# A gated delta-rule layer with two expert layers: the triangular inverse and the recurrence in one program block, ordered by semaphores

## The edit

The bodies of the first block become plain functions (`inverse_sync`, `inverse_vector`, `inverse_gpsimd`, `inverse_tensor`, `inverse_scalar`), otherwise as they were. Each engine calls its function at the start of its part of the second block. The barrier between the two is gone. Three new semaphores (`d_ri`, `a_ri`, `p_ek`) count the writes of `RI` by VectorE and ScalarE and those of `EK` by GpSimd, and TensorE waits for them ahead of the recurrence. SyncE issues all 12 fill transfers one after the other.

```diff
+            d_ri = sem("b_dri")
+            a_ri = sem("b_ari")
+            p_ek = sem("b_pek")
...
-            with nc.Block() as block:
...
-                @block.vector
-                def _(dve):
+            def inverse_vector(dve):
...
-                        dve.tensor_scalar(grp(RI, g)[0:H, :, H:P], quad(bank[4 + g][0:H, 0:4 * H]), -1.0, None, ALU.mult)
+                    dve.tensor_scalar(grp(RI, g)[0:H, :, H:P], quad(bank[4 + g][0:H, 0:4 * H]), -1.0, None,
+                                      ALU.mult).then_inc(d_ri, 1)
...
-                        pool.tensor_tensor(grp(EK, g), kv(g, 0), last_col(dec[:, 1, 4 * g:4 * g + 4], P), ALU.mult)
+                    pool.tensor_tensor(grp(EK, g), kv(g, 0), last_col(dec[:, 1, 4 * g:4 * g + 4], P),
+                                       ALU.mult).then_inc(p_ek, 1)
...
-                        act.activation(grp(RI, g)[H:P, :, H:P], grp(RB, g)[H:P, :, :], ACT.Copy)
+                    act.activation(grp(RI, g)[H:P, :, H:P], grp(RB, g)[H:P, :, :], ACT.Copy).then_inc(a_ri, 1)
...
                 @block.sync
                 def _(sp):
+                    inverse_sync(sp)
                     fill_rows(sp, fills[FIRST_FILLS:])
 
                 @block.tensor
                 def _(pe):
+                    inverse_tensor(pe)
+
+                    def inverted(g):
+                        pe.wait_ge(d_ri, g + 1)
+                        pe.wait_ge(a_ri, g + 1)
+
...
+                    inverted(0)
                     update(0)
+                    inverted(1)
                     zt(1)
+                    inverted(CHUNKS - 1)
+                    pe.wait_ge(p_ek, CHUNKS)
                     for g in range(CHUNKS):
...
                 def _(act):
+                    inverse_scalar(act)
+
...
                 def _(pool):
+                    inverse_gpsimd(pool)
...
                 def _(dve):
+                    inverse_vector(dve)
+
```

More of the change, by code:

```diff
@@ L534, in build @@
             a_r = sem("b_ar")
+            d_ri = sem("b_dri")
+            a_ri = sem("b_ari")
+            p_ek = sem("b_pek")
             KTb = s2("KTb", [P, 4, P])
             kbTb = s2("kbTb", [P, 4, P])
-            with nc.Block() as block:
[L539 to L551, removed]
-                @block.vector
-                def _(dve):
-                    for g in range(CHUNKS):
[L557 to L561, removed]
-                    for g in range(CHUNKS):
[L563 to L570, removed]
-                        if g:
[L573 to L592, removed]
@@ new lines, in grp, with col, kv, inverse_sync @@
+            def grp(t, g):
+                return t[:, 4 * g:4 * g + 4, :]
+            def col(t, g):
+                return last_col(t[:, 4 * g:4 * g + 4], P)
+            def kv(g, c):
+                return kvqg[:, 4 * g:4 * g + 4, c, :]
+            def inverse_sync(sp):
+                sp.wait_ge(s_fillz, 2)
+                fill_rows(sp, fills[:FIRST_FILLS])
+            def inverse_vector(dve):
+                for g in range(CHUNKS):
+                    dve.tensor_tensor(kv(g, 0), kv(g, 0), col(rn, g), ALU.mult).then_inc(d_kn, 1)
+                    dve.wait_ge(d_kn, g + 1)
+                    dve.tensor_tensor(grp(kb, g), kv(g, 0), col(beta, g), ALU.mult).then_inc(d_kb, 1)
+                    dve.tensor_tensor(kv(g, 1), kv(g, 1), col(beta, g), ALU.mult).then_inc(d_kb, 1)
+                dve.tensor_tensor(bd[:, :], beta[:, :], dec[:, 0, :], ALU.mult).then_inc(d_kn, 1)
+                for g in range(CHUNKS):
+                    dve.wait_ge(q_tr, 5 * g + 3)
+                    dve.tensor_copy(grp(QT, g), quad(bank[2][:, :])).then_inc(d_ev, 1)
+                    dve.wait_ge(q_tr, 5 * g + 5)
+                    dve.tensor_copy(grp(gateT, g), quad(bank[4][:, :])).then_inc(d_ev, 1)
+                    dve.wait_ge(q_at, g + 1)
+                    dve.wait_ge(p_dt, g + 1)
+                    dve.tensor_tensor(grp(AT, g), quad(bank[6][:, :]), grp(DT, g), ALU.mult).then_inc(d_at, 1)
+                    dve.wait_ge(d_at, g + 1)
+                    if g:
+                        dve.wait_ge(d_r0, g)
+                    dve.tensor_tensor(t_a[:, :, :], grp(AT, g), mid_col(C[:, PAIRS, :], 4), ALU.mult).then_inc(d_c, 1)
+                    dve.wait_ge(d_c, g + 1)
+                    for h in HALVES:
+                        last = dve.tensor_tensor(grp(RB, g)[h, :, :], mid_col(C[h, IDENT, h], 4), t_a[h, :, h], ALU.subtract)
+                    last.then_inc(d_r0, 1)
+                chain.run(dve, dve.tensor_tensor(X[:, :, :], X[:, :, :], mid_col(bo_b[:, :], TILES), ALU.add))
+                for lv in range(1, last_lv):
+                    for g in range(CHUNKS):
+                        dve.wait_ge(q_y, lv * 4 + g + 1 - 4)
+                        dve.tensor_tensor(grp(TB, g), grp(TB, g), quad(bank[4 + g][:, 0:4 * H]), ALU.subtract).then_inc(d_t, 1)
+                    if lv <= CHUNKS:
+                        g = lv - 1
+                        dve.wait_ge(d_kn, CHUNKS + 1)
+                        dve.tensor_tensor(grp(bgK, g), kv(g, 0), col(bd, g), ALU.mult)
+                dve.memset(RI[H:P, :, 0:H], 0.0)
+                dve.wait_ge(a_r, last_lv * 4)
+                for g in range(CHUNKS):
+                    dve.tensor_copy(grp(RI, g)[0:H, :, 0:H], grp(RB, g)[0:H, :, :])
+                for g in range(CHUNKS):
+                    dve.wait_ge(q_y, last_lv * 4 + g + 1 - 4)
+                    dve.tensor_scalar(grp(RI, g)[0:H, :, H:P], quad(bank[4 + g][0:H, 0:4 * H]), -1.0, None,
+                                      ALU.mult).then_inc(d_ri, 1)
@@ new lines, in inverse_gpsimd @@
+            def inverse_gpsimd(pool):
+                for g in range(CHUNKS):
+                    pool.tensor_tensor(grp(rla, g), mid_col(C[:, TRI_INC, :], 4), col(la, g), ALU.mult).then_inc(p_el, 1)
+                    pool.tensor_tensor(grp(gQ, g), kv(g, 2), last_col(dec[:, 0, 4 * g:4 * g + 4], P), ALU.mult).then_inc(p_el, 1)
+                    pool.wait_ge(a_lt, g + 1)
+                    pool.tensor_tensor(grp(DT, g), grp(DT, g), mid_col(C[:, TRI_INC, :], 4), ALU.mult).then_inc(p_dt, 1)
+                pool.wait_ge(q_lt, CHUNKS)
+                for lv in range(1, last_lv):
+                    for g in range(CHUNKS):
+                        pool.wait_ge(d_at, g + 1)
+                        pool.wait_ge(q_x, lv * 4 + (g + 1 - 4))
+                        pool.tensor_tensor(grp(AM, g), grp(AT, g),
+                                           mid_col(C[:, PAIRS + lv, :], 4),
+                                           ALU.mult).then_inc(p_am, 1)
+                for g in range(CHUNKS):
+                    pool.tensor_tensor(grp(EK, g), kv(g, 0), last_col(dec[:, 1, 4 * g:4 * g + 4], P),
+                                       ALU.mult).then_inc(p_ek, 1)
@@ new lines, in inverse_tensor, with blocks, turned @@
+            def inverse_tensor(pe):
+                def blocks(dst, lhsT, rhs):
+                    for b in range(SEQS):
+                        for h in HALVES:
+                            last = pe.matmul(dst[h, b * H:(b + 1) * H], lhsT(b, h), rhs(b, h), start=True, stop=True)
+                    return last
+                def turned(dst, src, g):
+                    return blocks(dst, lambda b, h: src[h, 4 * g + b, :], lambda b, h: C[h, IDENT, h])
+                pe.sem_inc(q_x, 4)
+                for g in range(CHUNKS):
+                    pe.wait_ge(p_el, 2 * g + 1)
+                    if g:
+                        pe.wait_ge(a_lt, g)
+                    pe.matmul(bank[5][:, :], C[:, LOW_STRICT, :], grp(rla, g).rearrange("p a n -> p (a n)"),
+                              start=True, stop=True).then_inc(q_lt, 1)
+                    pe.wait_ge(d_kb, 2 * g + 2)
+                    pe.wait_ge(p_el, 2 * g + 2)
+                    for i, src in enumerate((kv(g, 0), grp(kb, g), kv(g, 2), grp(gQ, g), kv(g, 3))):
+                        if g:
+                            if i in (2, 4):
+                                pe.wait_ge(d_ev, 2 * g - (1 if i == 2 else 0))
+                            else:
+                                pe.wait_ge(a_ev, 3 * (g - 1) + {0: 1, 1: 2, 3: 3}[i])
+                        for b in range(SEQS):
+                            last = pe.transpose(bank[i][:, b * P:(b + 1) * P], src[:, b, :], ident)
+                        last.then_inc(q_tr, 1)
+                    pe.wait_ge(a_ev, 3 * g + 2)
+                    if g:
+                        pe.wait_ge(d_at, g)
+                    for b in range(SEQS):
+                        last = pe.matmul(bank[6][:, b * P:(b + 1) * P], KTb[:, b, :], kbTb[:, b, :], start=True, stop=True)
+                    last.then_inc(q_at, 1)
+                for g in range(CHUNKS):
+                    pe.wait_ge(d_r0, g + 1)
+                    pe.wait_ge(a_lt, CHUNKS)
+                    if g >= 2:
+                        pe.wait_ge(a_t0, g - 1)
```

(115 more changed lines are left out.)

## What the kernel has to compute

```python
def step(S, inp):                      # first layer, one row after the other
    q_t, k_t, v_t, a_t, b_t, g_t = inp
    Sk = jnp.einsum('bij,bj->bi', S, k_t)
    a = a_t[:, :, None]
    b = b_t[:, :, None]
    S_new = a * (S - b * (Sk[:, :, None] * k_t[:, None, :])) + b * (v_t[:, :, None] * k_t[:, None, :])
    o = jnp.einsum('bi,bij->bj', q_t, S_new) * g_t
    return (S_new, o)
...
x = x + _L0_attn_ref(_layernorm(x, axis=-1), ...)   # the recurrence above
x = x + _L0_ffn_ref(_layernorm(x, axis=-1), ...)    # one of 8 experts
x = x + _L1_attn_ref(_layernorm(x, axis=-1), ...)   # cross-attention
x = x + _L1_ffn_ref(_layernorm(x, axis=-1), ...)    # two of 8 experts
```

## The kernel as it stood

| | before |
|---|---|
| median of 3 runs | 693.59 us (693.15 to 696.26) |
| the profiled execution, its own time | 695.37 us |
| its span in the trace | 693.2 us |
| TensorE busy | 606.5 us (87%) |
| VectorE busy | 423.2 us (61%) |
| ScalarE busy | 336.9 us (49%) |
| GpSimd busy | 178.3 us (26%) |

### Profiler output for the unedited kernel

How to read it: one execution, slowest core, us unless ns; L and a number is a source line. 1 busy time by engine, 2 the same in 40 slices (tenths; PEclk the granted TensorE clock), 3 DMA queues, 4 the chain that set the end, 5 groups by cost and what they waited for, 6 DMA issues and landing times.

```text
span 693.2 us, 16566 instructions
## 1 busy us (share of the span) xinstructions
PE 606.5 (87%) x4980; PEld 505.4 (73%) x4980; DVE 423.2 (61%) x1548; ACT 336.9 (49%) x888; POOL 178.3 (26%) x256
## 2 busy tenths in 40 slices
PE   2967799989679929999999999999999989999990
PEld 1546798965379816677777777777777789899990
DVE  6589644566136627866767676766677756644443
ACT  1663354125434405565555656555555546555650
POOL 0045791002626510000202020110202033634441
PEclk9988999988979959999999999999999999999995
DMA  7169307850156471000000000000000456487745
GB/s 231 41 126 206 68 5 133 143 153 16 47 173 201 130 213 2 1 1 1 16 0 15 0 12 4 8 8 0 15 0 16 142 160 194 144 278 217 236 126 182
DMA packets 67312, 63.54 MB, mean 92 GB/s; under 512 B 18284, under 2 KB 49009, under 8 KB 66992
## 3 DMA queue, kind: packets, MB, share of 16 engines
q1 hardware_dynamic: 63728, 56.39, 31.5%
q0 software_dynamic: 3520, 6.35, 2.7%
HBM read 43.75 MB, written 19.89 MB: 92 GB/s over the span
## 4 chain that ended last, share of the span: by engine, by line
PE 51%; DVE 4%; issue 3%; DMA 2%; ACT 2%; POOL 1%; SPq 0%; ACTq 0%; DVEq 0%; POOLq 0%
PE bank L1690 16%; PE bank L1652 15%; PE bank L1710 8%; PE bank L1259 6%; PE bank L1291 3%; DMA e_back<-byrow 1%; POOL byrow L1416 1%; ACT e_hg L1326 1%; DVE X L1396 1%; DVE e_hT L1366 1%; DMA e_W<-in_w1b 0%; DMA t_back<-byrow 0%; PE bank L1254 0%; DVE X L1956 0%; DVE st L109 0%
## 5 line engine op out<-in xcount | busy, mean ns | idle before, releaser
L1690 PEld LDWEIGHTS bank<-wide,t_PT 128*128 128x128 f32 x1024 | 131.5, 192 | 54.0 <-issue 46.5
L1690 PE MATMUL bank<-wide,t_PT 128*128 128x128 f32 x1024 | 136.9, 277 | 2.7 <-DVE X L1956 2.3
L1784 ACT ACTIVATE t_PT<-bank 128x512 f32<-128x512 f32 x128 | 76.4, 597 | 126.3 <-PE bank L1710 126.3
L1652 PE MATMUL bank<-wide,t_xq 128*128 128x512 f32 x256 | 132.8, 601 | 0.8 <-POOL t_xq L1597 0.8
L1810 DVE TENSOR_REDUCE t_nmx<-bank 128x1 f32<-128x512 f32 x128 | 88.2, 689 | 51.7 <-PE bank L1652 48.1
L1753 ACT ACTIVATE t_Pr<-bank,t_nmx 128x512 f32<-128x512 f32 x128 | 87.2, 681 | 4.6 <-DVE t_nmx L1810 4.6
L1416 POOL DMA_INDIRECT byrow<-e_y,e_dst x62 | 60.5, 976 | 87.3 <-ACT e_y L1338 62.8
L1710 PE MATMUL bank<-C,t_Pr 128*128 128x128 f32 x512 | 77.3, 274 | 0.5 <-ACT t_Pr L1753 0.5
L1366 DVE SCALAR_TENSOR_TENSOR e_hT<-bank,c,e_hg 128x128 f32<-128x128 f32 x156 | 44.2, 345 | 53.2 <-PE bank L1291 33.7
L1611 POOL DMA_INDIRECT slots<-t_rows,plan_i x28 | 27.1, 969 | 169.2 <-DVE plan_i L1938 162.8
L1259 PE MATMUL bank<-e_xT,e_W 128*128 128x128 f32 x496 | 69.3, 279 | 1.2 <-DMA e_W<-in_w1a 1.2
(11 more groups left out here) (292 smaller groups left out, 927.8 us busy)
## 6 DMA issues: line engine op xcount, KB each, us to landing
slots<-fill SPq DMA_DIRECT2D x10, 1040.0 KB, 16.1
e_WG<-in_wgb SPq DMA_DIRECT2D x39, 256.0 KB
e_W<-in_w1b SPq DMA_DIRECT2D x39, 256.0 KB
e_W<-in_w1a SPq DMA_DIRECT2D x23, 256.0 KB
e_xs<-slots SPq DMA_DIRECT2D x62, 65.0 KB, 2.8
w2a<-in_w2a SPq DMA_DIRECT2D x1, 2048.0 KB, 7.8
u<-in_w2b SPq DMA_DIRECT2D x1, 2048.0 KB, 9.9
e_back<-byrow SPq DMA_DIRECT2D x4, 512.0 KB, 6.7
```

Source lines behind the costliest of these rows:

```text
L1652: pe.matmul(BS[u % 4][:, :], xq[u // HEADS][:, :], Kq[:, hd, :], start=True, stop=True).then_inc(s_s, 1)
L1690: last = pe.matmul(BO[:, 0:D], PT[u % 2][:, t * P:(t + 1) * P], VW[:, u % HEADS, t, :], start=(t == 0), stop=(t == KT_N - 1))
L1784: act.activation(PT[u % 2][:, :], BT[u % 2][:, :], ACT.Copy).then_inc(s_pt, 1)
```

## Timing with the edit

Slower: a run takes 0.88% more time than it did.

| | before | after |
|---|---|---|
| median | 695.7 us (693.15 to 697.27, 12 runs) | 700.82 us (698.66 to 704.85, 12 runs) |
| ratio to before | | 1.0088, 95% interval 1.0065 to 1.0111 |
| the profiled execution, its own time | 695.37 us | 698.66 us |
| its span in the trace | 693.2 us | 696.8 us |

The change makes the kernel slower by 0.88%, which is 6.1 us of 695.7 (4.5 to 7.7 by the interval); the two medians are 5.1 us apart. The forecast was 692.9 us, with 691.2 to 695.6 as the range.

What follows compares the result with a forecast made beforehand. The prediction took TensorE to bound the kernel where the change acts. Taking the barrier's pause off the time before, 693.59 - 0.76 = 692.83 us, it forecast 692.9 us, with 691.2 to 695.6 as the range.

Steps and rivals of the forecast that it cites:

- the barrier costs 0.76 us of idle TensorE: Between inverse and recurrence: TensorE pauses from 109.38 to 110.14 us, and the path gets shorter by the whole pause, 0.7 to 0.8 us.
- the new waits: Ahead of the recurrence: TensorE's waits for RI and EK should be met when it comes to them, adding no time.
- the recurrence loses nothing beside the fills: In the recurrence: TensorE was 95% busy beside a DMA share of 1.04, so the fills' going gives nothing back.
- the fills could move for nothing: In the levels, from about 75 us on: five fills move to where the DMA share was 0.04, with no cost counted.
- The size of a packet: TensorE's code: 33 packets for some 9,960 instructions, one for every 300, so a packet each 5 us in the levels.
- The rival: In the levels: four or five code packets beside fills each come 1 us late, about 697.5 us; slower by over 0.5%, chance 0.10.
- The starting point: Whole kernel: the time before was taken as 693.59 us, from which 0.76 us was subtracted.

## Afterwards

### Why the prediction was wrong

The main cause of the outcome is that five fill transfers (1040 KB each, the last one less), which had run beside the recurrence, ran beside the levels of the inverse once the barrier no longer held SyncE back. There they delayed packets of TensorE's own code. TensorE stopped for 3.15 and 1.69 us at products that waited for nothing the trace shows, and took another 1.3 us at a lower clock behind the first stop. From level 1 to its end the inverse took 7.16 us longer, the removed barrier gave 0.76 us back, and the kernel went from 695.7 to 700.8 us by the medians (ratio 1.0088). With the fills alone moved forward and the barrier kept, the kernel took 705.5 us (ratio 1.0159). With the barrier gone and the fills held back until the inverse was complete, it took 692.3 us (0.9947). That the code is the link between fills and pauses rests on the traces: every pause follows a late packet of code, and the pauses of the unrolled kernels stand one, two or more whole packets of about 253 instructions apart. With levels 1 to 5 of TensorE as a loop of five turns, which needs six packets fewer, one traced execution had no such pause and the other one of 4.27 us, in the first turn, which has to be loaded; the later turns had none beside the same fills. The times of the looped kernels alone would not show it: with early fills their ratios to before were 1.0092 and 1.004, with the fills held 1.0013, and the intervals of the last two overlap.

- **That the barrier costs 0.76 us of idle TensorE was right.** The recurrence now follows the inverse without idle time, and the new waits are all met when TensorE comes to them. In the kernel with the fills put back, the timed gain was even larger, 1.4 to 6.0 us by its interval; only 0.76 of it was found in the trace.
- **That the recurrence loses nothing beside the fills, and so gains nothing without them, was right.** It takes 33.43 us with them and 33.52 without.
- **That the fills could move for nothing was the step that failed.** The forecast, 693.59 - 0.76, has no term for them: the levels were taken as free for the fills since the DMA share there was 0.04, and the recurrence was seen to bear them, TensorE 95% busy beside a share of 1.04. With the fills beside it the inverse took 7.16 us longer. The measure that mattered was not the busy share but how fast code is used up. The recurrence uses 433 instructions in 26 us. The levels use 1,022 in 17, and at full clock 384 in 5.6 us.
- **The size of a packet was set too high.** The prediction spread 33 packets over all 9,960 instructions and had one for every 300, one each 5 us. The trace of before has one in about 3.7 us in the levels, and 384 instructions in 5.6 us then make it about 256. The kernels with TensorE's levels 1 to 5 as a loop agree: four turns of 384 instructions less to load, six packets fewer (27 in place of 33), again 256 each. The Trainium skill, in "Runtime: NRT & Kernel Launch", section "Instruction fetch mechanics", says the same: blocks of 16 KiB, 256 instructions. It adds that crossing a block costs little that is not hidden. Before, the trace agrees, with no pause for issue in the levels. Beside the fills it does not, with 3.15 and 1.69 us, and the measurement decides.
- **The rival was named and given too little.** The prediction had late code as the strongest way to end slower, at about 697.5 us with a chance of 0.10, by four or five packets each 1 us late. What happened was one packet 10 us behind its forerunner where before had 6, and a second 5.5 us behind where before had about 4. No row of the profile before spoke against the danger, since none showed dense code beside fills, and the absence of a sign was read as safety.
- **The clock was left out.** A pause of 3.15 us is followed by a group of 3.33 us in place of 2.03, with the granted clock at 0.55 from 86 to 88 us. A stop of 3 us is thus dearer than its length; behind the pause of 1.69 us the group took 2.08.
- **The traced span is a poor witness of the time here.** It grew by 3.6 us, while the timed ratio says 6.1. The routing took 50.24 us in the trace before and 47.68 after, at a mean granted clock of 0.84 and 0.91. In the kernel with the fills put back it was long again, 50.75 us, and in two executions of one and the same looped kernel with early fills it took 47.58 and 50.54. It does not go with the change.
- **The starting point was low, by chance.** The forecast subtracts from 693.59 us, the median of three runs; twelve give 695.7. From there the same sum gives 694.9, so this is not what made it wrong.

What stays open is why a packet comes late. That the fills do it is shown, by moving them alone in both directions. That several fills queue up ahead of it is not needed, as fills issued one at a time left pauses of 1.20, 3.11 and 2.24 us (702.4 us, ratio 1.0121); whether the packet waits behind what is left of the one fill was not tested, though in that kernel the three packets ahead of the pauses lie at the end of a fill. Also open is the part of the gain of the held fills beyond 0.76 us.

### What to carry to other kernels

A barrier also holds back whatever stands behind it on idle queues. Before it is taken away, list the transfers that it will release, and ask what the engines do in the stretch into which they will move; put a wait back on those that would land badly (here two waits on SyncE turned 1.0088 into 0.9947). Long unrolled code of very short instructions was fragile beside bulk transfers here: look at how many instructions a stretch uses per microsecond, find the packets of the instruction queue in it, and take "issue" in the middle of a group, with a gap in those packets just before, as a sign of missing code.

### What the runs showed of the hardware that was not expected

- After each late packet of code TensorE starts again well behind the packet itself. The packets lie in the half microseconds that begin at 83.5 and 94.0 us after the change and at 85.0 in the looped kernel; TensorE goes on at 86.56, 97.17 and 88.25 us, which is 3.1 to 3.3 us after those begin. Over all eight pauses of 1.2 us or more in the traces with early fills, it goes on 2.5 to 3.1 us after the tenth of a microsecond that has the packet. The packet's own time on its engine is 14 to 17% of that half microsecond on 16 engines, 1.1 to 1.4 us. What fills the rest was not tried.
- Each pause of 3 us or more is followed by some microseconds of a lower granted clock: the first full group (61 to 64 products) behind pauses of 3.11 to 4.48 us takes 3.06 to 3.68 us, and 2.03 at full clock. Behind pauses of 1.20 to 2.24 us it took 2.02 to 2.08.
- One kernel's time varies by as much as the effect at issue or more: 698.66 to 704.85 us for the change, and 691.83 to 701.21 and 692.81 to 703.09 for the kernel before in the two later comparisons. Such a spread does not need early fills. The two profiled executions of the looped kernel with early fills, 694.0 and 703.3 us of span, differ by 5.5 us from level 1 to the recurrence, 4.27 of it one pause, and by 3.0 us in the routing, at a mean granted clock of 0.91 and 0.84.
